# Projections of two cross-attention layers from fp16 high/low pairs in place of fp32r pairs

### Which function is being tuned?

```python
# layer 0
q = layernorm(x) @ Wq0;  k = layernorm(ctx) @ Wk0;  v = layernorm(ctx) @ Wv0
x = x + softmax(q k^T / sqrt(32)) v
# layer 1
q = x @ Wq1.T + bq;  k = ctx @ Wk1.T + bk;  v = ctx @ Wv1.T + bv
x = layernorm(softmax(q k^T / sqrt(32)) v @ Wo.T + bo + x) * ln_gamma + ln_beta
```

### Which lines change?

All fp32r tiles (weights of both query projections and of the output projection, the turned tiles xT and cT, and the tiles of the once-made keys and values that share their memory) become fp16. The weights are held times eight, so that the factor is taken out again where a projection's result is read, or in the scale of the exponential. The number of matmuls and their shapes stay.

```diff
+    WS = 8.0
-        w_q0 = [sb(f"w_q0_{i}", [P, KC, D], F32R) for i in range(2)]
+        w_q0 = [sb(f"w_q0_{i}", [P, KC, D], F16) for i in range(2)]
...
-        xT = [sb(f"xT{i}", [P, KC, ROWS], F32R) for i in range(2)]
-        cT = [sb(f"cT{i}", [P, KC, ROWS], F32R) for i in range(2)]
+        xT = [sb(f"xT{i}", [P, KC, ROWS], F16) for i in range(2)]
+        cT = [sb(f"cT{i}", [P, KC, ROWS], F16) for i in range(2)]
...
-                    act.activation(high[:], raw[:], ACT.Copy).then_inc(s_whigh, 1)
+                    act.activation(high[:], raw[:], ACT.Copy, scale=WS).then_inc(s_whigh, 1)
...
-                act.activation(p, p, ACT.Exp).then_inc(s_exp, 1)
+                act.activation(p, p, ACT.Exp, scale=SCALE / WS).then_inc(s_exp, 1)
...
-                    dve.tensor_tensor(low[:], raw[:], high[:].bitcast(F32), ALU.subtract).then_inc(s_wlow, 1)
+                    dve.scalar_tensor_tensor(low[:], raw[:], WS, high[:], ALU.mult, ALU.subtract).then_inc(s_wlow, 1)
...
-                dve.tensor_scalar(kf[g % 2], key_bank(g)[:, 0:BC], SCALE, cols[:, BKS if LAYERS[q] else ZERO, g:g + 1],
+                dve.tensor_scalar(kf[g % 2], key_bank(g)[:, 0:BC], 1.0 / WS, cols[:, BK if LAYERS[q] else ZERO, g:g + 1],
                                   ALU.mult, ALU.add).then_inc(s_kfull, 1)
...
-                    dve.tensor_tensor(zc[:, t, :], bank_of(kind, t, b), x1b[:, t, :], ALU.add).then_inc(s_low, 1)
+                    dve.scalar_tensor_tensor(zc[:, t, :], bank_of(kind, t, b), 1.0 / WS, x1b[:, t, :],
+                                             ALU.mult, ALU.add).then_inc(s_low, 1)
...
-                    dve.tensor_tensor(dst, src, high.bitcast(F32), ALU.subtract).then_inc(s_low, 1)
+                    dve.tensor_tensor(dst, src, high, ALU.subtract).then_inc(s_low, 1)
```

More of the change, by code:

```diff
@@ L24 @@
 F32 = mybir.dt.float32
-F32R = mybir.dt.float32r
 F16 = mybir.dt.float16
@@ L214, in build @@
         ones = sb("ones", [P, P])
-        w_q0 = [sb(f"w_q0_{i}", [P, KC, D], F32R) for i in range(2)]
-        w_q1 = [sb(f"w_q1_{i}", [P, KC, D], F32R) for i in range(2)]
-        w_o = [sb(f"w_o_{i}", [P, KC, D], F32R) for i in range(2)]
+        w_q0 = [sb(f"w_q0_{i}", [P, KC, D], F16) for i in range(2)]
+        w_q1 = [sb(f"w_q1_{i}", [P, KC, D], F16) for i in range(2)]
+        w_o = [sb(f"w_o_{i}", [P, KC, D], F16) for i in range(2)]
         k_all = [sb(f"k_all{l}", [P, B, 2, H // GH, C], F16) for l in range(2)]
@@ L224, in build @@
         cols = sb("cols", [P, 10, KC])
-        GX, BX, GF, BF, BQ, BK, BQ0, BKS, ZERO = range(9)
+        GX, BX, GF, BF, BQ, BK, BQ0, GXS, BQS, ZERO = range(10)
         rows_bc = sb("rows_bc", [P, 3, D])
@@ L336, in build @@
         jobs = [(w1v[1], None, wk), (w1v[2], None, wv), (wview(wk0), None, wk), (wview(wv0), None, wv),
-                (wview(wq0), GX, w_q0), (w1v[0], None, w_q1), (wview(woT), None, w_o)]
+                (wview(wq0), GXS, w_q0), (w1v[0], None, w_q1), (wview(woT), None, w_o)]
         LAYERS = (1, 0)
@@ L788, in high_low @@
             return qT[0 if kind == "qa" else 1][i][:, t, :], bank_of(kind, t, b)
-        bias_col = {"qa": BQ0, "qb": BQ}
+        bias_col = {"qa": BQ0, "qb": BQS}
         @block.scalar
@@ L801, in weights_high @@
                 if scale is None:
-                    act.activation(high[:], raw[:], ACT.Copy).then_inc(s_whigh, 1)
+                    act.activation(high[:], raw[:], ACT.Copy, scale=WS).then_inc(s_whigh, 1)
                     return
-                act.wait_ge(s_cols, 16 * 6)
+                act.wait_ge(s_bks, 3)
                 for k in range(KC):
@@ L966, in split_context @@
                 dve.wait_ge(s_fsplit, 2 * q + 1)
-                dve.tensor_tensor(low, fnT, high.bitcast(F32), ALU.subtract).then_inc(s_fsplit, 1)
+                dve.tensor_tensor(low, fnT, high, ALU.subtract).then_inc(s_fsplit, 1)
             def weights_low(n):
@@ L977, in weights_low @@
                     ins = dve.scalar_tensor_tensor(low[:, k, :], raw[:, k, :], cols[:, scale, k:k + 1],
-                                                   high[:, k, :].bitcast(F32), ALU.mult, ALU.subtract)
+                                                   high[:, k, :], ALU.mult, ALU.subtract)
                 ins.then_inc(s_wlow, 1)
@@ L1004, in value_full @@
                     dve.wait_ge(s_rows, 16)
-                    dve.tensor_tensor(vf[b % 2][0:C, :], value_bank(b)[0:C, :], bv_bc[0:C, :],
-                                      ALU.add).then_inc(s_vfull, 1)
-                else:
-                    dve.tensor_copy(vf[b % 2][0:C, :], value_bank(b)[0:C, :]).then_inc(s_vfull, 1)
+                    dve.scalar_tensor_tensor(vf[b % 2][0:C, :], value_bank(b)[0:C, :], 1.0 / WS, bv_bc[0:C, :],
+                                             ALU.mult, ALU.add).then_inc(s_vfull, 1)
+                else:
+                    dve.tensor_scalar(vf[b % 2][0:C, :], value_bank(b)[0:C, :], 1.0 / WS, None,
+                                      ALU.mult).then_inc(s_vfull, 1)
             def value_low(q, b):
@@ L1049, in _ @@
             dve.wait_ge(s_cols, 16 * 6)
-            dve.tensor_scalar(cols[:, BKS, :], cols[:, BK, :], SCALE, None, ALU.mult).then_inc(s_bks, 1)
+            dve.tensor_scalar(cols[:, GXS, :], cols[:, GX, :], WS, None, ALU.mult).then_inc(s_bks, 1)
+            dve.tensor_scalar(cols[:, BQS, :], cols[:, BQ, :], WS, None, ALU.mult).then_inc(s_bks, 1)
             dve.memset(cols[:, ZERO, :], 0.0).then_inc(s_bks, 1)
-            dve.wait_ge(s_bks, 2)
+            dve.wait_ge(s_bks, 3)
             dve.wait_ge(s_fsplit, 2)
@@ L1200, in round_ @@
                             dve.wait_ge(s_bias0, KC)
-                            dve.tensor_copy(cols[:, BQ0, :], key_bank(1)[:, 0:KC]).then_inc(s_bq0, 1)
+                            dve.tensor_scalar(cols[:, BQ0, :], key_bank(1)[:, 0:KC], WS, None, ALU.mult).then_inc(s_bq0, 1)
                             dve.wait_ge(s_bq0, 1)
```

### What does the profiler show before the change?

One profiled execution on the slowest core, in us unless ns is written; L12 is line 12 of the kernel. 1 busy time (PEld: TensorE's weight loads), 2 busy tenths in 40 slices (PEclk: granted clock), 3 DMA queues, 4 the chain that ended last, 5 costly groups with the idle time before them and its releaser, 6 DMA issues.

```text
span 1289.3 us, 29725 instructions
## 1 busy us (share of the span) xinstructions
PE 1191.2 (92%) x9968; PEld 983.4 (76%) x9968; DVE 1083.5 (84%) x2371; ACT 788.4 (61%) x1407; POOL 481.4 (37%) x783
## 2 busy tenths in 40 slices
PE   5877899999999999999999999999999999999796
PEld 4656688787787878788787888788787878788674
DVE  5757888888888888888888888888888888888875
ACT  3345665757566666667566666766666666665542
POOL 5202313525262433526252433525252342515242
PEclk9979999999999999999999999999999999999998
DMA  6343010202011020202011020202011020100001
GB/s 211 70 92 125 22 53 18 83 9 81 16 50 39 24 73 16 81 8 73 24 41 49 24 73 8 89 8 73 16 41 56 16 81 9 59 9 26 9 17 42
DMA packets 53620, 61.88 MB, mean 48 GB/s; under 512 B 24085, under 2 KB 24597, under 8 KB 53577
## 3 DMA queue, kind: packets, MB, share of 16 engines
q1 hardware_dynamic: 53577, 61.31, 15.0%
HBM read 26.44 MB, written 16.78 MB: 34 GB/s over the span
## 4 chain that ended last, share of the span: by engine, by line
PE 68%; DVE 17%; issue 7%; ACT 3%; SPq 2%; DMA 2%; DVEq 0%; POOL 0%; POOLq 0%; ACTq 0%
PE misc L597 27%; PE misc L705 14%; PE scores L725 10%; PE turned L735 7%; PE heads_out L753 6%; DVE xT L1089 4%; DVE probT L1124 3%; DVE top L1109 3%; PE scores L691 3%; SPq L394 2%; DVE prob L1117 2%; ACT q_all L864 1%; DVE x L1146 1%; DMA xin<-xnew 1%; DVE rden L1132 1%
## 5 line engine op out<-in xcount | busy, mean ns | idle before, releaser
L597 PE MATMUL misc<-xT,w_q 128*128 128x512 f32 x1476 | 388.9, 408 | 11.3 <-DVE xT L1089 9.9
L597 PEld LDWEIGHTS misc<-xT,w_q 128*128 128x128 f32 x1476 | 268.7, 189 | 72.7 <-DVE xT L1089 14.7
L725 PE MATMUL scores<-k_now,q_all 128*128 128x308 f16 x1536 | 246.2, 297 | 23.5 <-DVE xT L1089 17.3
L907 ACT ACTIVATE probT<-turned 128x384 f16<-128x384 f32 (+1 forms) x512 | 194.3, 434 | 119.0 <-PE turned L735 118.6
L1124 DVE TENSOR_TENSOR probT<-turned,probT 128x384 f16<-128x384 f32 (+1 forms) x512 | 235.9, 461 | 4.1 <-ACT probT L907 4.0
L902 ACT ACTIVATE prob<-prob 128x616 f32<-128x616 f32 x256 | 184.9, 722 | 51.5 <-DVE prob L1117 51.0
L1117 DVE TENSOR_TENSOR prob<-scores,top 128x616 f32<-128x616 f32 x256 | 203.4, 795 | 12.4
L735 PE MATMUL turned<-ident,prob 128*128 128x128 f32 x1280 | 185.1, 276 | 25.0 <-DVE probT L1124 21.2
L705 PE MATMUL misc<-w_o,cT 128*128 128x512 f32 x756 | 201.8, 410 | 0.1
L1109 DVE TENSOR_REDUCE top<-scores 128x8 f32<-128x616 f32 x256 | 199.8, 781 | 1.2 <-PE scores L725 1.1
L735 PEld LDWEIGHTS turned<-ident,prob 128*128 128x128 f32 x1280 | 151.8, 141 | 60.3 <-DVE probT L1124 17.1
(11 more groups left out here) (117 smaller groups left out, 1402.8 us busy)
## 6 DMA issues: line engine op xcount, KB each, us to landing
xnew<-x SPq DMA_DIRECT2D x64, 256.0 KB, 2.7
xin<-xnew SPq DMA_DIRECT2D x64, 256.0 KB, 2.7
result<-zc SPq DMA_DIRECT2D x64, 256.0 KB, 2.0
x1b<-w_turned SPq DMA_DIRECT2D x2, 1024.0 KB, 8.6
x<-w_turned SPq DMA_DIRECT2D x1, 1024.0 KB, 6.7
x<-wk SPq DMA_DIRECT2D x1, 1024.0 KB, 8.2
x1b<-wv SPq DMA_DIRECT2D x1, 1024.0 KB, 5.3
x<-wq SPq DMA_DIRECT2D x1, 1024.0 KB, 5.4
```

Source lines behind the costliest of these rows:

```text
L597: mm = pe.matmul(dst, w[a][:, k, g * P:(g + 1) * P], act[b][:, k, :], start=(n == 0), stop=(n == 3 * KC - 1))
L725: mm = pe.matmul(scores[:, half, g, 0:GK], q[i][:, 2 * half + g, t * P:(t + 1) * P], k_now[layer][:, j, 2 * half + g, :], start=(r == 0), ...
L907: act.activation(probT[HI][u % 2][:, a:z], turned[:, part, 0:z - a], ACT.Copy).then_inc(s_phigh, 1)
```

### How long did it take before?

| what | value |
|---|---|
| median of 3 runs (lowest to highest) | 1289.88 us (1289.14 to 1291.12) |
| span of the profiled execution | 1289.3 us |
| instructions | 29725 |
| busy: TensorE matmuls | 1191.2 us, 92% |
| busy: TensorE weight loads | 983.4 us, 76% |
| busy: VectorE | 1083.5 us, 84% |
| busy: ScalarE | 788.4 us, 61% |
| busy: GpSimd | 481.4 us, 37% |
| granted TensorE clock, mean | 0.985 of full speed |

### What happened to the run time?

Change in run time: -3.0%.

The change made the kernel faster, and by more than forecast: 1250.75 us median (1249.32 to 1251.78, 4 runs) against 1289.86 us before (1289.14 to 1291.12), a ratio of 0.9695 with a 95% interval of 0.9682 to 0.9709. That is 39 us, or 3.0%. The forecast was 1266 us with a range of 1255 to 1278 us. The profiled execution after spans 1247.0 us and is the fastest of its four runs (1249.32 us); the one before spans 1289.3 us, while in later repeats of that kernel a run of 1290.02 us, near the median, spans 1287.8 us. So the two spans lie 42.3 us apart, some 3 us more than the medians. Between 150 and 1200 us the granted TensorE clock is 1.00 of full speed, the 2.4 GHz level, in both kernels.

What follows compares the result with a forecast made beforehand. The prediction took the tensor engine, through its projection matmuls, to set the time. From 1289.9 us it took off 33 for faster matmuls and added 5 for longer VectorE instructions and 4 for waits: about 1266 us, range 1255 to 1278.

Steps and rivals of the forecast that it cites:

- TensorE sets the time, with 41% of the chain in the projections: Projection matmuls, lines 597 and 705: 27% + 14% of the chain that ended last, about 529 us of 1289.3.
- a projection would go from 2.81 to 2.63 us: Twelve projection matmuls at the fp16 score matmuls' pace per column: 0.18 us or 6.3% less each, 33 us of chain.
- VectorE's rewritten instructions would take 0.07 us more, and give 5 us back: Low halves of xT and cT and the output projection's sum: 0.68 to 0.75 us each, up to 5 us added.
- shorter projections would bring 4 us of new waits on VectorE: Vector engine, busy 84%, gets less time in each unit: 4 us more, booked as a judgement.
- VectorE might set the pace, 1308 us: Strongest rival: the 33 us turn into waits, and 256 longer instructions at 0.07 us add 18 us.
- fp16 would keep the spacing of 234 ns, 1294 us: Milder rival: projection matmuls of 512 columns come no faster in fp16, leaving about 1294 us.

### Why was the prediction right about the place and wrong about the size?

The main cause of the result is the spacing of the projection matmuls on TensorE: 216 ns with fp16 operands against 234 ns with fp32r, 2.59 against 2.81 us for the twelve of a projection. The projections' share of the chain that ended last fell from 521 to 480 us, 41 of the 42.3 us by which the profiled executions differ. With the operand types alone put back and every other edit kept, the kernel took 1289.73 us, as before (ratio 0.9998, interval 0.9989 to 1.0008). So the type is the whole gain, and the weights held times eight are free. Of the miss, the largest part, 8 us, is a pace that was forecast too slow; 5 us were booked for VectorE instructions that did not get longer, and 4 us for waits.

**That TensorE sets the time, with 41% of the chain in the projections: right.** The time that the matmuls gave up came off the end almost in full.

**That a projection would go from 2.81 to 2.63 us: right in kind, mis-sized by 0.04 us.** The pace was taken from the fp16 score matmuls, 132 ns for 308 columns, and carried in proportion to 512 columns, 219 ns. Part of the 132 ns is a small fixed amount that does not grow with the columns: 216 - 132 = 84 ns for the 204 columns more is 0.41 ns a column, which leaves some 5 ns of the 132 by these rounded figures. The gain is 0.22 us of 2.81, or 7.8%; on 521 us of chain that is 41 us, where 33 were forecast. The Trainium skill, "TensorE: Matmul & The Clock Gate", section "Back-to-back issue gap", gives the gap of a single matmul at full clock as the columns divided by 2.4 plus 2.5 ns, 216 ns for 512, and for a stream of weight loads and matmuls in turn a lower figure, some 131 ns for 512. This trace, a stream of such pairs at a granted clock of 1.00, agrees with the first, at 216 ns, and not with the second.

**That VectorE's rewritten instructions would take 0.07 us more, and give 5 us back: wrong, and nothing was given back.** The low halves and the sums stayed at 681 ns. The figure came from the queries' low half, 751 ns, a scalar_tensor_tensor that already worked on fp16, and was carried over as a bound; what sets that instruction apart, for 61 of the 70 ns, is that it reads its bias from a column of memory. When the 256 rewritten instructions were made to read their factor from such a column as well, they went from 681 to 742 ns with fp32 and with fp16 output alike, and the kernel took 1256.37 us, 5.6 us more than the kernel after. So the step that failed is the duration of the instruction. The count of those on the chain was sound: 75 or so of 256, at 0.06 to 0.07 us each, is about 5 us.

**That shorter projections would bring 4 us of new waits on VectorE: too much, as far as the spread lets one see.** The waits that recur in every block are unchanged (21.2 us for the low half of the probabilities, 17 us for that of xT). All of TensorE's waits for VectorE rose by 2.8 us, from 77.5 to 80.3 us by the sum of their rows, in a few waits that occur one to three times, and against that the first query projection starts 2.1 us sooner (69.8 against 71.9 us).

**That VectorE might set the pace, 1308 us: ruled out here.** It was 84% busy before and 87% after, and 12.7 us more of work on it moved the end by 5.6 us. It is not far behind, though: with the projections cut to 128 to 384 columns it was 92 to 93% busy, and there the step from fp32r to fp16 took 54.1 us off TensorE's busy time and only 11.5 us off the kernel (one run each). That fp16 would keep the spacing of 234 ns, 1294 us, fell by the trace itself, with 216 ns.

Put together, it is 41 us in place of 33, nothing in place of 5, and little in place of 4. From 1289.9 us the 41 us alone leave 1249 us; 1250.75 us were measured. The 2 us between may be those added waits or the spread of the runs (1249.32 to 1251.78 us), which were not told apart.

What stays open is why an fp32r matmul takes longer. With the projections cut to 384, 256 and 128 columns, the matmuls behind the first of a group came every 176, 119 and 111 ns in fp32r and every 163, 109 and 56 ns in fp16. From 512 to 256 columns the difference shrinks from 18 to 10 ns, so most of it goes with the columns, 0.45 ns a column against 0.42, and some 3 ns do not. The weight load, 188 ns with fp32r against 98 ns with fp16 in these traces, is not simply exposed, since 119 ns is less than 188. The Trainium skill, same page, section "Weight-path perf modes", says that the fast weight load is on for 128 weights of a type that is not FP32. It does not name fp32r; the two load times would fit if fp32r counted as FP32, and no run here shows that. Whether loads slow the stream was not separated, and what sets the 111 ns at 128 columns stays open as well.

### What carries over to other kernels?

Where a TensorE that hardly waits sets the end, what one matmul gives up comes off the time once for each matmul on the chain, so read the spacing in its dense stretches, not the duration of one, and leave out the first matmul of a group. Carry a spacing from one size to another with two points or with the fixed part set apart; and before a longer instruction is booked as a cost, look for a form in the same trace that differs in one thing alone, the type or the operand. A second engine at 87% may still have room: what counts is how many of its instructions stand on the chain. That room ends: at 92 to 93%, in the kernels with the narrow projections, most of TensorE's gain became waits.

### What did the runs show of the hardware that was not expected?

- With 128 x 128 weights at a granted clock of 1.00, fp32r matmuls are spaced at 234, 176 and 119 ns for 512, 384 and 256 columns, and fp16 ones at 216, 163 and 109 ns: fp16 is worth 8 to 9%. At 128 columns it is 111 against 56 ns, a factor of two.
- On VectorE, a scalar_tensor_tensor with a constant factor takes as long as the tensor_tensor it replaces (681 ns for 512 columns from PSUM). One whose factor is read from a [128 x 1] column takes 742 ns, and the one that reads its bias from a column 751 ns.
- Reading and writing fp16 in place of fp32r changed neither VectorE's time (680 to 681 ns) nor, for the low halves, the waits behind them.
